# Negated row maxima as three bf16 terms, with new orders and banks, and three weight loads put behind a wait

### What does this kernel compute?

```python
# l0: cross attention of x on ctx, with biases
scores = einsum('bhqd,bhkd->bhqk', Q, K) / sqrt(16)
attn = jax.nn.softmax(scores, axis=-1)          # row maximum subtracted
x = layernorm(einsum(attn, V) @ Wo + bo + x)    # x: (8, 256, 256)
# sa: self attention with a mask on queries; ca: cross attention on ctx
e = exp(clip(q @ k.T / 4, -50, 50));  a = (e / sum(e)) @ v @ wo
x = layernorm(x + a)
# ff
x = layernorm(x + gelu(x @ w1 + b1) @ w2 + b2)  # w1: (256, 1024)
```

### Which lines change?

The high and low float32r parts become three bf16 terms: the maximum is rounded to bf16, the rest is kept in float32, rounded to bf16, and what remains is rounded again. That is four VectorE operations for each tile in place of two. `negpad`, `negT` and `ones` are bf16, the turn is a bf16 matmul with a bf16 identity, and the matmul that subtracts has a three-row operand. Orders and banks are written anew for all stages. The loads of `wo_ca`, `w1` and `w2` wait until the second normed tile of l0 has been turned. The diff, cut to its core (sa, ca and ff also have neighbouring steps swapped, and other banks):

```diff
-        negpad = sb("negpad", [P, T, HALVES, EO, P], F32R)
-        negT = [sb(f"negT{t}", [P, 4 * P], F32R) for t in range(T)]
-        ones = sb("ones", [P, P], F32R)
+        rest = sb("rest", [P, T, HALVES, EO, ROWTILES])
+        negpad = sb("negpad", [P, T, HALVES, EO, P], BF16)
+        negT = [sb(f"negT{t}", [P, 4 * P], BF16) for t in range(T)]
+        ones, ident16 = sb("ones", [P, P], BF16), sb("ident16", [P, P], BF16)
...
             for name, to, dram in loads:
+                if name == LATE_LOADS[0]:
+                    sp.wait_ge(*l0.xnT_full.at(1))
                 sp.dma_start(to, dram).then_inc(loaded[name], 16)
...
-                        last = turn(ps[:, l0.bank["turn"][t], n * P:(n + 1) * P], negpad[:, t, half, e, :].bitcast(F32))
+                        last = mm(ps[:, l0.bank["turn"][t], n * P:(n + 1) * P], negpad[:, t, half, e, :], ident16[:], n == 0, n == 3,
+                                  shared=True)
...
-                    at, bank = slice(32 * j, 32 * j + 2), l0.bank["scores"][t, kt][j // 2] + j % 2
+                    at, bank = slice(32 * j, 32 * j + 3), l0.bank["scores"][t, kt][j // 2] + j % 2
...
+            pe.wait_ge(*l0.max_done.at(1, 1, 1))
+            max_scores(1, 0)
+            pe.wait_ge(loaded["ca_kv"], 16)
+            pe.wait_ge(*l0.v_out.at(0))
+            project_half(ca, "k", 1)
+            pe.wait_ge(ident16_ready, 1)
             pe.wait_ge(*l0.neg_low.at(0))
             turn_neg(0)
-            pe.wait_ge(*l0.max_done.at(1, 1, 1))
-            max_scores(1, 0)
+            pe.wait_ge(*l0.max_done.at(1, 0, 1))
+            scores(l0, 0, 1)
             pe.wait_ge(*l0.negT_out.at(0))
-            pe.wait_ge(*l0.max_done.at(1, 1, 0))
-            scores(l0, 0, 1)
             subtract_max(0, 1)
-            pe.wait_ge(loaded["ca_kv"], 16)
-            pe.wait_ge(*l0.max_done.at(1, 0, 1))
-            project_half(ca, "k", 1)
+            pe.wait_ge(*l0.max_done.at(1, 0, 0))
+            scores(l0, 0, 0)
+            subtract_max(0, 0)
+            pe.wait_ge(*l0.exp_done.at(0, 1, 0))
+            attend(l0, 0, 1, 0, first=True)
             pe.wait_ge(*l0.neg_low.at(1))
             turn_neg(1)
-            pe.wait_ge(*l0.exp_done.at(0, 1, 0))
-            scores(l0, 0, 0)
-            subtract_max(0, 0)
...
+            def neg_high(t):
+                nc.vector.tensor_copy(term(t, 0), rneg[:, t].rearrange("p f j e -> p f e j")).then_inc(*l0.neg_high.next(t))
+
+            def neg_rest(t):
+                nc.vector.tensor_tensor(rest[:, t], rneg[:, t].rearrange("p f j e -> p f e j"), term(t, 0), ALU.subtract
+                                        ).then_inc(*l0.neg_rest.next(t))
+
+            def neg_middle(t):
+                nc.vector.tensor_copy(term(t, 1), rest[:, t]).then_inc(*l0.neg_middle.next(t))
+
+            def neg_low(t):
+                nc.vector.tensor_tensor(term(t, 2), rest[:, t], term(t, 1), ALU.subtract).then_inc(*l0.neg_low.next(t))
```

More of the change, by code:

```diff
@@ L8 @@
 F32 = mybir.dt.float32
-F32R = mybir.dt.float32r
 BF16 = mybir.dt.bfloat16
@@ L44 @@
 BANKS = {
[L45 to L55, removed]
+    "l0": {"q": (0, 1), "k": (0, 1), "v": (0, 1), "turn": (1, 3),
+           "max": {(0, 0): (2, 4), (0, 1): (6, 2), (1, 0): (6, 2), (1, 1): (4, 6)},
+           "scores": {(0, 0): (0, 6), (0, 1): (2, 4), (1, 0): (0, 4), (1, 1): (6, 0)}, "acc": ((2, 3), (5, 4)),
+           "out": (2, 3), "xnT": ((1, 2), (4, 1))},
@@ new lines @@
+    "sa": {"q": (0, 6), "k": (2, 1), "v": (5, 7),
+           "scores": {(0, 0): (6, 2), (0, 1): (0, 4), (1, 0): (2, 4), (1, 1): (0, 4)}, "acc": ((7, 6), (0, 1)),
+           "out": (6, 4), "xnT": ((0, 5), (4, 5))},
+    "ca": {"q": (5, 2), "k": (7, 0), "v": (6, 0),
+           "scores": {(0, 0): (0, 2), (0, 1): (0, 6), (1, 0): (6, 0), (1, 1): (4, 6)}, "acc": ((0, 1), (7, 3)),
+           "out": (2, 2), "xnT": ((6, 0), (7, 6))},
+    "ff": {"up": {(t, f): bank for t, banks in enumerate(((6, 0, 1, 3, 1, 0, 3, 0), (0, 2, 3, 7, 6, 1, 3, 6)))
@@ L80 @@
                         [(0, 0), (0, 1), (1, 0), (1, 1)]),
[L81 to L84, removed]
+        "av_full": [(0, 1, 1), (0, 0, 1), (0, 0, 0), (0, 1, 0), (1, 1, 0), (1, 0, 0), (1, 0, 1), (1, 1, 1)],
+        **dict.fromkeys(("exp_done", "clip_done"),
+                        [(0, 0, 0), (0, 0, 1), (0, 1, 1), (0, 1, 0), (1, 0, 1), (1, 0, 0), (1, 1, 0), (1, 1, 1)]),
+        **dict.fromkeys(("acc_turned", "den_done", "den_kept"),
                         [(0, 1), (0, 0), (1, 0), (1, 1)]),
-        "xg_done": [(1,), (0,)],
+        **dict.fromkeys(("norm_done", "ctxT_out"),
+                        [(0, 1), (0, 0), (1, 1), (1, 0)]),
     },
@@ L227, in build @@
         zeros_ready, ident_filled, ident_ready = sem("zeros_ready"), sem("ident_filled"), sem("ident_ready")
-        mask_ready, max_ready, ones_ready, half_ready, eps_ready = (sem(n + "_ready") for n in ("mask", "max", "ones", "half", "eps"))
+        mask_ready, max_ready, ones_ready, half_ready, eps_ready, ident16_ready = (
+            sem(n + "_ready") for n in ("mask", "max", "ones", "half", "eps", "ident16"))
         keep_ready, resid0_ready, beta_b2_ready = sem("keep_ready"), sem("resid0_ready"), sem("beta_b2_ready")
@@ L366, in _ @@
             pe.wait_ge(loaded["wv_l0"], 16)
[L367 to L370, removed]
             pe.wait_ge(*l0.v_seeded.at(1))
             project_v(l0, 1)
-            pe.wait_ge(ident_ready, 1)
+            pe.wait_ge(*l0.max_done.at(0, 1, 0))
+            max_scores(1, 1)
+            project_v(l0, 0)
+            pe.wait_ge(*l0.max_done.at(1, 1, 1))
[4 more added lines that the diff above has]
+            pe.wait_ge(ident16_ready, 1)
             pe.wait_ge(*l0.neg_low.at(0))
             turn_neg(0)
-            pe.wait_ge(*l0.max_done.at(1, 1, 1))
-            max_scores(1, 0)
+            pe.wait_ge(*l0.max_done.at(1, 0, 1))
+            scores(l0, 0, 1)
             pe.wait_ge(*l0.negT_out.at(0))
-            pe.wait_ge(*l0.max_done.at(1, 1, 0))
-            scores(l0, 0, 1)
             subtract_max(0, 1)
-            pe.wait_ge(loaded["ca_kv"], 16)
-            pe.wait_ge(*l0.max_done.at(1, 0, 1))
-            project_half(ca, "k", 1)
+            pe.wait_ge(*l0.max_done.at(1, 0, 0))
[3 more added lines that the diff above has]
+            attend(l0, 0, 1, 0, first=True)
             pe.wait_ge(*l0.neg_low.at(1))
             turn_neg(1)
-            pe.wait_ge(*l0.exp_done.at(0, 1, 0))
-            scores(l0, 0, 0)
-            subtract_max(0, 0)
+            pe.wait_ge(*l0.exp_done.at(0, 0, 0))
+            attend(l0, 0, 0, 0)
+            pe.wait_ge(*l0.exp_done.at(0, 1, 1))
+            scores(l0, 1, 0)
             pe.wait_ge(*l0.negT_out.at(1))
-            scores(l0, 1, 0)
             subtract_max(1, 0)
-            pe.wait_ge(*l0.exp_done.at(0, 0, 0))
-            attend(l0, 0, 1, 0, first=True)
             attend(l0, 0, 1, 1, first=True)
-            attend(l0, 0, 0, 0)
             pe.wait_ge(*l0.exp_done.at(0, 0, 1))
@@ L422, in _ @@
             pe.wait_ge(loaded["sa_in"], 16)
+            pe.wait_ge(*l0.xT_out_0.at(0))
             pe.wait_ge(*l0.xT_out_1.at(0))
-            pe.wait_ge(*l0.xT_out_0.at(0))
             project_tile(sa, "k", 0)
-            pe.wait_ge(*ca.v_out.at(1))
             project_tile(sa, "q", 0)
-            project_v(sa, 0)
             pe.wait_ge(*l0.xn_done.at(1))
             turn_norm(l0, 1)
-            pe.wait_ge(*sa.k_out.at(0))
-            pe.wait_ge(*sa.q_out.at(0))
-            scores(sa, 0, 0)
+            project_v(sa, 0)
             pe.wait_ge(*l0.xT_out_0.at(1))
@@ L436, in _ @@
             project_tile(sa, "k", 1)
-            project_tile(sa, "q", 1)
+            pe.wait_ge(*sa.q_out.at(0))
+            scores(sa, 0, 0)
             pe.wait_ge(*sa.k_out.at(1))
             scores(sa, 0, 1)
+            pe.wait_ge(*sa.exp_done.at(0, 0, 0))
+            project_tile(sa, "q", 1)
             project_v(sa, 1)
+            pe.wait_ge(*sa.exp_done.at(0, 1, 1))
             pe.wait_ge(*sa.q_out.at(1))
-            pe.wait_ge(*sa.exp_done.at(0, 1, 1))
             scores(sa, 1, 0)
             pe.wait_ge(*sa.v_out.at(1))
-            attend(sa, 0, 0, 1, first=True)
             pe.wait_ge(*sa.clip_done.at(0, 1, 1))
-            attend(sa, 0, 1, 1)
+            attend(sa, 0, 1, 1, first=True)
+            attend(sa, 0, 0, 1)
             attend(sa, 0, 0, 0, first=True)
@@ L450, in _ @@
             attend(sa, 0, 1, 0)
-            pe.wait_ge(*sa.exp_done.at(1, 0, 0))
+            pe.wait_ge(*sa.exp_done.at(1, 0, 1))
             scores(sa, 1, 1)
             pe.wait_ge(*sa.acc_turned.at(0, 0))
-            project_v(ca, 0)
+            project_half(ca, "k", 0)
             pe.wait_ge(loaded["wo_sa"], 16)
             pe.wait_ge(*sa.out_seeded.at(0))
-            pe.wait_ge(*sa.ctxT_out.at(0, 1))
-            project_out(sa, 0, 1, first=True)
             pe.wait_ge(*sa.ctxT_out.at(0, 0))
[L460 to L464, removed]
```

(126 more changed lines are left out.)

159 lines of the change are left out of this document (76 added, 83 removed).

### What did one profiled run look like?

The page is one execution under the profiler, slowest core; times in us unless marked ns, Lnnn a source line. Parts: engine busy times, 40 slices in busy tenths (PEclk is TensorE's granted clock), DMA queues, the critical chain, the costliest instruction groups (busy, mean ns, idle before and its releaser), DMA issues.

```text
span 86.9 us, 2116 instructions; the slowest of 8 cores (86.1 to 86.9 us)
## 1 busy us (share of the span) xinstructions
PE 75.8 (87%) x901; PEld 56.7 (65%) x901; DVE 50.0 (58%) x123; ACT 42.5 (49%) x74; POOL 20.7 (24%) x35
## 2 busy tenths in 40 slices
PE   3968968998999999999999969599997999999910
PEld 1335636674886869796778846467654999899800
DVE  1030589998008594607699697699997822170070
ACT  6002033217798822386969220892989351743400
POOL 6900000500000203910000400994026326020020
PEclk9999999999999999999999999999999999999998
DMA  0989999889998000000000000000000000001001
GB/s 1 306 162 331 343 352 270 182 174 290 354 370 317 8 0 4 0 8 0 0 8 0 0 0 8 0 0 0 4 8 0 0 0 0 0 8 60 0 0 60
DMA packets 2457, 7.88 MB, mean 91 GB/s; under 512 B 272, under 2 KB 528, under 8 KB 2064
## 3 DMA queue, kind: packets, MB, share of 16 engines
q1 hardware_dynamic: 2448, 7.75, 29.6%
HBM read 7.48 MB, written 0.26 MB: 89 GB/s over the span
## 4 chain that ended last, share of the span: by engine, by line
PE 57%; DVE 16%; issue 9%; DMA 7%; ACT 3%; POOL 2%; SPq 1%; POOLq 1%; DVEq 0%
PE ps L248 55%; DMA qk<-in_qk 7%; DVE rneg L778 7%; DVE probs L796 3%; ACT probs L583 2%; PE ps L251 2%; POOL rstd L1099 2%; DVE xn L825 1%; DVE acc L799 1%; DVE stats L819 1%; SPq L239 1%; POOLq L162 1%; DVE out_rows L838 1%; ACT l_kT L589 1%; ACT sa_normT L607 1%
## 5 line engine op out<-in xcount | busy, mean ns | idle before, releaser
L583 ACT ACTIVATE probs<-ps 128x1024 f32<-128x1024 f32 x24 | 23.6, 1026 | 8.7 <-PE ps L248 8.7
L1099 POOL TENSOR_TENSOR rstd<-mv,neg_half 128x1 f32<-128x1 f32 x8 | 5.1, 635 | 49.2 <-DVE mv L822 49.2
L796 DVE TENSOR_SCALAR probs<-probs 128x1024 f32<-128x1024 f32 x16 | 11.4, 728 | 4.1 <-ACT probs L583 4.1
L778 DVE TENSOR_REDUCE rneg<-ps 128x4 f32<-128x1024 f32 x8 | 9.4, 1219 | 1.0 <-PE ps L248 1.0
L248 PEld LDWEIGHTS ps<-ca_normT,w 128*128 128x128 f32 x64 | 8.4, 191 | 0.7 <-issue 0.2
L799 DVE STREAM_TRANSPOSE acc<-ps 128x256 f32<-128x256 f32 x12 | 5.2, 437 | 6.1 <-PE ps L248 6.0
L248 PE MATMUL ps<-ca_normT,w 128*128 128x128 f32 x64 | 8.7, 277 | 0.0
L819 DVE BATCH_NORM_STATS2 stats<-ps 128x6 f32<-128x256 f32 x8 | 3.5, 433 | 8.7 <-PE ps L248 8.7
L248 PE MATMUL ps<-w,hidden 128*128 128x256 f32 x32 | 8.4, 380 | 0.0
L612 ACT ACTIVATE hidden<-ps,wo_pack 128x128 f32<-128x128 f32 x16 | 5.5, 369 | 5.3 <-PE ps L248 5.2
L248 PEld LDWEIGHTS ps<-w,hidden 128*128 128x128 f32 x32 | 5.4, 191 | 0.4
(11 more groups left out here) (96 smaller groups left out, 126.8 us busy)
## 6 DMA issues: line engine op xcount, KB each, us to landing
w<-in_L_xattn_w SPq DMA_DIRECT2D x2, 1024.0 KB, 19.1
rows<-in_rows SPq DMA_DIRECT2D x1, 1152.0 KB, 15.6
sa_in<-in_sa_in SPq DMA_DIRECT2D x1, 768.0 KB, 9.1
ca_kv<-in_ca_kv SPq DMA_DIRECT2D x1, 512.0 KB, 10.2
xq_pack<-in_xq SPq DMA_DIRECT2D x1, 386.0 KB, 3.7
ck<-in_ck SPq DMA_DIRECT2D x1, 384.0 KB, 5.6
wo_pack<-in_wo_l SPq DMA_DIRECT2D x1, 266.5 KB, 7.1
qk<-in_qk SPq DMA_DIRECT2D x1, 256.0 KB, 6.4
```

The source lines that it names most:

```text
L583: nc.scalar.activation(probs[2 * t + kt][:, 2 * p:2 * p + 2, :], ps[:, at:at + 2, :], ACT.Exp, scale=SCALE).then_inc(*ph.exp_done.next(t, ...
L778: nc.vector.tensor_reduce(rneg[:, t, half, 2 * p:2 * p + 2, :], ps[:, at:at + 2, :].rearrange("p j (e n) -> p j e n", e=EO), AX.X, ALU.max ...
L796: nc.vector.tensor_scalar(at, at, CLIP_LO, CLIP_HI, ALU.max, ALU.min).then_inc(*ph.clip_done.next(t, kt, p))
L1099: nc.gpsimd.tensor_tensor(rstd[:, t:t + 1], mv[:, t, 1:2], neg_half[:, t:t + 1], ALU.pow).then_inc(*rstd_done.next(t))
```

### How fast was the old version?

| | before |
|---|---|
| measured times of three runs | 88.73, 89.52, 98.49 us, median 89.52 |
| profiled execution, own time | 88.68 us |
| span of the slowest core in it (core 7) | 86.9 us |
| spans of the eight cores | 86.1 to 86.9 us |
| granted TensorE clock, per core | 0.989 to 1.000 |
| TensorE matmul busy | 75.8 us (87%) |
| VectorE busy | 50.0 us (58%) |
| ScalarE busy | 42.5 us (49%) |
| DMA moved | 7.88 MB |

### What happened to the run time?

The kernel now needs 0.97% more time.

| | before | changed |
|---|---|---|
| median, 12 runs each | 88.72 us | 89.63 us |
| ratio (95% interval) | 1 | 1.0097 (1.007 to 1.0123) |
| span of the slowest core in the profile | 86.9 us | 87.9 us |
| spans of the eight cores | 86.1 to 86.9 us | 87.0 to 87.9 us |

Here and in the experiments the ratio and its interval leave out the executions in which the cores of one die ran at a lower clock (three of the twelve of the kernel before) and those over 1.5% above the fastest of the same kernel. The loss is 0.91 us between the medians and 0.86 us by the ratio: small, but clear of noise, and not the way that was forecast.

What follows compares the result with a forecast made beforehand. VectorE was taken to bound the kernel from the first row maxima to about 21 us, TensorE from 22. Gains of 0.5 us in l0 and 0.4 later, off 89.2, gave 88.3 us, 86.9 to 89.8 in 8 of 10 cases.

Steps and rivals of the forecast that it cites:

- two shorter turns: In l0, turning the maxima in bf16 takes 0.39 us or less against 0.66: 0.3 saved per tile, 0.6 in all.
- the new order: In l0, second scores of key tile 0 no longer stand behind tile 1's turn, which started after 0.38 us idle: 0.3 gained.
- the longer splits: In l0, two more VectorE operations of 0.18 us in each split, some 0.4 a tile: 0.4 us lost in the sum.
- the later stages: After l0, TensorE idles 1.86 us from 45 to 60 us; new orders there were given 0.4 us gained.
- The subtractions: In l0, the matmuls that subtract the maxima stay at 512 columns; bf16 was counted as saving nothing.
- near 21.3 us: In l0, start of the first exponential, in place of 19.90; ScalarE has room for about half of that delay.
- the forecast's own way to the slower side: In l0, exponentials start 1.4 us later, ScalarE's chain limits, nothing is won back: 90.6 us; slower by over 2% given 0.11.
- The late loads: Delayed weight loads have 25 us until they are needed and change nothing.
- 89.2 us: Whole kernel: the base time, middle of the undisturbed times, from which the 0.9 us gain was taken.

### Why was the prediction wrong?

The forecast was 88.3 us and faster by 0.9 us; the kernel took 89.63 us, 0.91 us slower. Its sum gave l0 a gain of 0.5 us (0.6 for two shorter turns, 0.3 for the new order, less 0.4 for the longer splits) and the later stages 0.4.

**The main cause was not in the forecast: a shared PSUM bank at the start.** The forecast took the first row maxima as they were and costed only what comes behind them. But the new bank table lays the first half of the keys into the bank of the first half of the queries, and the keys' projection now waits until VectorE has copied the queries out. The first row maximum starts at 11.16 us in place of 10.32 on the latest core, 0.84 us later. With the wait put into the kernel before, and nothing else, it took 89.49 us beside 88.88, a ratio of 1.0069 (1.0024 to 1.0115). With the wait taken out of the changed kernel (and the load of ca_kv asked for earlier) the first row maximum of a core with equally late query matmuls, ended at 7.04 us, starts at 10.34, 0.82 us earlier. In the kernel before with the longer split alone, three cores had query matmuls as late as that, and first maxima at 10.00 to 10.44. The wait costs most on the core whose query matmuls end last: they end at 5.98 to 7.04 us, and the first maximum comes 4.1 us behind them on every core.

**The second cause was in the forecast, and mis-sized: the longer split.** The forecast put two more VectorE operations of 0.18 us at 0.4 us a tile, charged it once for both tiles, and set 0.6 us of TensorE gains against it. Measured by itself, with all orders as before, the three-term split made the stretch from the first row maximum to the first layer norm's statistics 0.72 us longer (19.26 in place of 18.54) and the kernel 0.87% slower (ratio 1.0029 to 1.0146). Each split grew by 0.5 us and both stood on VectorE's chain, so the second turn started 1.0 us later, of which TensorE gave back 0.27. Alone it thus costs about as much as the wait does alone. But in the changed kernel, where the order is another, the terms cost 0.30 us: with two float32r terms the stretch was 18.68 us in place of 18.98 on the six cores that waited for no load.

The saving of a turn was about right: 0.40 in place of 0.66 us, 0.26 saved where 0.3 was forecast. The subtractions were put at no saving; four of them took 0.40 in place of 0.60 us, but it did not show in the stretch: with the three terms alone, from the second turn to the statistics 0.27 to 0.28 us were saved, and the turn accounts for 0.26. It was the step from work saved to time saved that failed.

**The new order of l0 was to gain 0.3 us and pays only beside the longer split.** With the three terms the stretch is 18.98 us in the new order and 19.26 in the old; with two float32r terms it is 18.68 in the new and 18.54 in the old. The exponentials became the limit: the first one was forecast near 21.3 us, and it comes 10.93 us behind the first row maximum, which is 21.25 for a start at 10.32, where before it came 9.58 behind it. The statistics then follow it by 8.04 to 8.06 us on all cores, with the three terms and with two float32r terms alike. From 22 to 26 us ScalarE is busy 3.89 of 4.00 us and TensorE 3.57, where it had been full. That the exponentials start 1.4 us later and ScalarE's chain becomes the limit was the forecast's own way to the slower side; it came about, for 0.44 us in place of 1.4.

**Two figures held.** The new orders of the later stages were given 0.4 us, and from the first statistics to the end the median core takes 57.66 in place of 58.04 us, 0.38 less. The 0.4 was an allowance out of 1.86 us of idle TensorE and not worked out, so that it fits is in part luck; the slowest core took 57.90 there, and no run has the later orders and banks by themselves. The late loads were said to change nothing: alone they gave 88.85 us beside 88.88, a ratio of 0.9996 (0.9942 to 1.005).

The sum also started from 89.2 us, called the middle of 88.73 and 89.52, which is 89.1; twelve executions have a median of 88.72. The base was thus 0.5 us high, beside the error of the parts.

The account by the traces: 0.84 us for the start, 0.44 for l0 behind it, less 0.38 for the later stages, 0.90 us, where 0.91 was measured between the medians and 0.86 by the ratio. What is not shown is that undoing both causes in the changed kernel returns all of it. With the wait alone taken out, one core took 88.9 or 89.0 us in each of three executions, and the ratio rose to 1.0211; in the one with a trace that core had waited 1.38 us for the load of ca_kv, and its granted clock fell to 0.50. Without the wait, with the load of ca_kv asked for earlier and idle matmuls in two gaps of TensorE, it took 1.004 (0.999 to 1.009) of the kernel before, which is some 0.5 us returned. With two float32r terms in the changed kernel the ratio was 1.0085 (1.005 to 1.012) beside the changed kernel's 1.0097, and in its trace two cores waited for the same load.

### What carries over to other kernels?

When a change reassigns PSUM banks, read the first tenth of the stream too: list for every write the last reader of its bank, and compare the wait that this adds with what now hides it on the slowest core, not on the typical one. Work taken off TensorE is worth time only where TensorE is not waiting for the engine that got the extra work; here 0.26 us a turn was paid for with 0.5 us a split on the chain. When the end of a piece of work varies by 1 us over eight cores, as that of the query matmuls here, what hangs on it costs what it costs on the latest core; where a load comes later anyway, the variation costs nothing.

### What did the runs show of the hardware that was not expected?

**A small copy that took 2.32 us on some cores and 0.88 on others.** The float32 to bf16 copy of the identity took 2.32 us on five cores of the changed kernel, 1.35 on one, and 0.88 on the two others, with GpSimd clearing buffers beside it (timeline, core 7, then core 4):

```profile
2.17 2.32 DVE L867 CAST ident<-ident 128x128 bf16<-128x128 f32 x1
```

```profile
2.17 0.88 DVE L867 CAST ident<-ident 128x128 bf16<-128x128 f32 x1
2.92 0.60 POOL L1146 MEMSET l_v_ones<- 128x512 f32 x1
```

On core 7 the copy lasts, over four clears, until the last long one has ended at 4.37 us; on core 4 it gets in between, and GpSimd's next clear takes 0.60 in place of 0.52 us. The split's first operation shows the same: 0.68 us on core 7 beside a GpSimd addition, 0.19 alone. The Trainium skill, page "SBUF — State Buffer", section "SBUF: two separate sides", says that VectorE and GpSimd share one pair of ports under an exclusive lock, which a VectorE operation in a two-port mode, or a GpSimd operation, holds for a whole instruction. The traces agree in kind, with 2.32 against 0.88 us, though on core 7 the copy was held up by more than one instruction, and no view tells the copy's mode. None of this was on the path here: the copy ends at 4.49 us and VectorE next works at 7.05.

**The first matmuls at two speeds.** The four query matmuls took from 1.03 to 1.91 us on different cores. The idle matmuls ahead of them, of 512 bf16 columns, took a mean of 0.63 us, and where the kernel with idle matmuls and two float32r terms has two more of the same shape at 19.1 us, the first of them took 0.38. Yet the granted clock of 0 to 5 us is given as 1.00 (2.4 GHz). So in that stretch the durations differ and the granted clock does not tell it.

**A clock that falls in the middle.** In experiments on the changed kernel without the wait, one core had a mean clock of 0.973 to 0.975 and 88.9 to 89.5 us in several executions. In the one with a trace TensorE had been busy 0.93 of 2.00 us before its granted clock fell to 0.50. It is not the change's alone: of the 19 executions of the kernel before that ran beside the two kernels with idle matmuls, two had a core of 88.9 and 89.5 us at 0.981. Nor is a long core always one with a lower clock: one had 88.9 us at 0.995, and one of the changed kernel 88.8 us at 1.000. The changed kernel itself showed no clock below 0.988 in 12 executions. Why not, and what brings it about where no load is late, stays open.
